# A second attention stage with routing: GpSimd's order of work within each head's step

## What was changed

GpSimd's routing piece for head h, called after the whole step before, is now called inside the step, between the copy of the next head's matrix and the split of the next head's values. The two inverse pieces move from heads 4 and 7 to heads 5 and 8; as they now come one split earlier within their step, each is one split and one matrix copy later in GpSimd's order than before. The other pieces keep their head number. The last sequence's routing, which has no head steps beside it, is called as before (`route_alone`). No other engine's program changes.

```diff
                 def step(b, h, nxt, last, this, older):
                     if nxt:
                         load_head(*before(b, h, -1))
+                    if this and not (isinstance(b, int) and b == 0):
+                        route(b - 1, h)
+                    if nxt:
                         split_values(*before(b, h, -1))
 
                 def route(g, h):
                     if h == 2:
                         bias_x2T(g)
-                    if h == 4:
+                    if h == 5:
                         inverse(g, 0)
-                    if h == 7:
+                    if h == 8:
                         inverse(g, 1)
                     if h == 10:
                         make_rows(g)
...
                         scatter(g, range(3, 6))
                     if h == 15:
                         scatter(g, range(6, 8))
+
+                def route_alone(g, h):
+                    if isinstance(g, int) and g == NG - 1:
+                        route(g, h)
                 load_head(0, 0)
                 split_values(0, 0)
-                steps(step, route)(pool)
+                steps(step, route_alone)(pool)
```

## The program it belongs to

```python
y = jnp.einsum('bnd,hde->bhne', x, Wkqv) + bkqv[None, :, None, :]
k, q, v = y[..., :Dm], y[..., Dm:2 * Dm], y[..., 2 * Dm:]
A = jnp.einsum('bhnd,bhmd->bhnm', q, k) / jnp.sqrt(jnp.float32(Dm))
A = jax.nn.softmax(jnp.where(mask[None, None], A, -jnp.inf), axis=-1)
sa = jnp.einsum('bhnm,bhmd->bnhd', A, v).reshape(Bm, Nm, Dm)
x = _layernorm(x + sa @ Wp + bp)
...
d2 = |x|^2 + |centroid|^2 - 2 * (x @ centroid.T)
w, sel = jax.lax.top_k(jnp.sqrt(jnp.maximum(d2, 1e-12)), 2)   # the two experts of a token
```

## The kernel as it stood

| | before |
|---|---|
| median of 3 runs | 2636.83 us (2634.38 to 2637.87) |
| the profiled execution | 2637.61 us, span 2635.8 us |
| TensorE (PE) busy | 2196.4 us, 83% |
| VectorE (DVE) busy | 1826.1 us, 69% |
| ScalarE (ACT) busy | 1578.3 us, 60% |
| GpSimd (POOL) busy | 1093.1 us, 41% |

### Its profile

One profiled execution on the slowest core, in us unless ns is written; L12 is line 12 of the kernel. 1 busy time (PEld: TensorE's weight loads), 2 busy tenths in 40 slices (PEclk: granted clock), 3 DMA queues, 4 the chain that ended last, 5 costly groups with the idle time before them and its releaser, 6 DMA issues. The chain is left out here.

```text
span 2635.8 us, 65692 instructions
## 1 busy us (share of the span) xinstructions
PE 2196.4 (83%) x16512; PEld 1627.7 (62%) x16513; DVE 1826.1 (69%) x6004; ACT 1578.3 (60%) x4002; POOL 1093.1 (41%) x2301
## 2 busy tenths in 40 slices
PE   5999999997988888888888888798798894799970
PEld 3777776765756555555555565565565563799970
DVE  6888888844867677676676676676676674466658
ACT  2555555554866566566566575575575672566665
POOL 5666666642233333333333333333333334455542
PEclk9999999988999999999999999999999997899995
DMA  1000000001000000000000000000200000122225
GB/s 31 25 24 20 22 24 24 24 11 45 2 10 9 9 7 9 9 7 8 10 7 6 13 4 9 13 4 9 85 4 9 11 7 23 53 60 59 60 72 160
DMA packets 79511, 65.69 MB, mean 25 GB/s; under 512 B 10220, under 2 KB 74360, under 8 KB 78858
## 3 DMA queue, kind: packets, MB, share of 16 engines
q1 hardware_dynamic: 70652, 46.75, 6.0%
q0 software_dynamic: 8704, 17.39, 2.0%
HBM read 33.61 MB, written 22.62 MB: 21 GB/s over the span
## 5 line engine op out<-in xcount | busy, mean ns | idle before, releaser
L1336 DVE SCALAR_TENSOR_TENSOR restT<-ps_t,leadT 128x512 f16<-128x512 f32 (+1 forms) x768 | 459.1, 598 | 150.3 <-ACT leadT L1270 77.9
L1270 ACT ACTIVATE leadT<-ps_t 128x512 f16<-128x512 f32 (+1 forms) x768 | 400.9, 522 | 211.3 <-PE ps_t L1136 210.4
L1119 PE MATMUL ps_s<-xT_all,qm 128*128 (+2 forms) x1024 | 495.5, 566 | 2.1 <-ACT qm L1251 0.8
L1136 PEld LDWEIGHTS ps_t<-ident,p 128*128 128x128 f32 x2560 | 329.6, 145 | 237.9 <-issue 170.8
L1110 PE MATMUL ps_qm<-xT_all,m_head 128*128 (+1 forms) x512 | 292.0, 654 | 209.0 <-POOL m_head L977 208.7
L1136 PE MATMUL ps_t<-ident,p 128*128 128x128 f32 x2560 | 420.8, 280 | 16.6 <-DVE restT L1336 15.8
L989 POOL CAST v_parts<-v_all 128x36 bf16 (+1 forms) x256 | 57.3, 224 | 906.0 <-PE ps_o L1150 906.0
L1326 DVE CUSTOM_DVE_ANT_0 ps_s<-ps_s,mask 128x512 f32<-128x512 f32 (+1 forms) x512 | 320.1, 625 | 68.4 <-PE ps_s L1119 63.8
L1326 DVE CUSTOM_DVE_ANT_0 ps_low<-ps_low,mask 128x256 f32<-128x256 f32 (+1 forms) x512 | 175.3, 384 | 275.4 <-PE ps_low L1119 266.0
L1261 ACT ACTIVATE p<-ps_s,neg_max 128x512 f32<-128x512 f32 (+1 forms) x512 | 323.9, 633 | 65.2 <-DVE neg_max L1326 55.4
L1251 ACT ACTIVATE qm<-ps_qm,mb_all 128x512 f32<-128x512 f32 x256 | 176.1, 688 | 296.8 <-PE ps_qm L1110 296.8
(11 more groups left out here) (228 smaller groups left out, 4383.7 us busy)
## 6 DMA issues: line engine op xcount, KB each, us to landing
row_in<-rows_dram SPq DMA_DIRECT2D x136, 64.5 KB, 1.8
y<-results SPq DMA_DIRECT2D x32, 256.0 KB, 3.3
xT<-in_xT SPq DMA_DIRECT2D x32, 128.0 KB, 2.1
xres<-in_xT SPq DMA_DIRECT2D x32, 128.0 KB, 2.1
xT_all<-x2T SPq DMA_DIRECT2D x32, 128.0 KB, 2.0
x_all<-rows SPq DMA_DIRECT2D x16, 256.0 KB, 2.6
out_x<-x SPq DMA_DIRECT2D x16, 256.0 KB, 2.2
xT_all<-in_wide SPq DMA_DIRECT2D x1, 2760.0 KB
```

The lines of the kernel that those rows point to most:

```text
L1119: mm = pe.matmul(ps_s[n], qm[j][:, n * P:(n + 1) * P], xT_all[:, bass.ds(b * S, (n + 1) * P)], start=True, stop=True)
L1136: mm = pe.transpose(ps_t[g][:, at + n * P:at + (n + 1) * P], probs[i][:, n * P:(n + 1) * P], ident[:, :])
L1270: act.activation(leadT[j][g][:, :], ps_t[g][:, 0:width[g]], ACT.Copy, scale=RAISE)\
L1336: dve.scalar_tensor_tensor(out=restT[j][g][:, :], in0=ps_t[g][:, 0:width[g]], scalar=RAISE, in1=leadT[j][g][:, :], op0=ALU.mult, op1=ALU.s ...
```

## Timing with the edit

Faster: a run takes 9.4% less time than it did.

The changed kernel took 2390.76 us (median of 4 runs, 2383.26 to 2397.16) against 2637.35 us of the kernel before beside it. The ratio is 0.9059, with a 95% interval of 0.9019 to 0.9099: 247 us, or 9.4%, faster. The profiled execution has a span of 2394.7 us.

What follows compares the result with a forecast made beforehand. TensorE was taken to bound the steps of heads, held up by GpSimd where routing comes in. Savings of 5.2 and 12.7 us, 17.9 us a sequence, times 15 gave 268 us; less some 20, 2636.8 - 250 = 2387 us, range 2355 to 2440.

Steps and rivals of the forecast that it cites:

- The main cause: Steps of heads: TensorE waits 181.3 us in 1300 us for m_head, behind GpSimd's routing pieces; the change moves these off the path.
- The pieces fit into GpSimd's wait: Steps with bias, rows piece or inverses: about 0.8 us each and 1.8 us each vanish, together 5.2 us a sequence.
- The scatters do not fit wholly: Three scatter steps: 5.9, 5.9 and 4.9 us in place of 10.4, 10.2 and 8.8, 12.7 us saved a sequence.
- The clock: Scatter steps: at granted clock 0.81 to 0.84 TensorE's work takes 6.2 to 6.75 us, not 4.7; included in the 12.7 us.
- What was taken off: Whole kernel: some 20 us off the 268 us sum, as VectorE, busy 4.1 to 4.3 us a step, and new short waits show next.
- The other side: Routing steps: early scatters hold back splits, weighted values come late, 1 us a sequence more, 2652 us; chance of slower 0.02.

## Afterwards

### Why the prediction was right

**The main cause.** GpSimd copies the next head's matrix for TensorE. Before, it did a routing piece between the split of the values, which can only begin at the end of TensorE's step, and that copy, so TensorE stood still until the piece was done: 208.7 us of waits for the matrix, and slow matmuls behind the long ones. With the piece behind the copy and ahead of the split, they were 15.8 us, and the time fell by 247 us. That it was the lateness of the matrix, and not the order by itself, was shown by a kernel with the old order that copied the matrix two heads ahead into four buffers: 2367.0 us against 2631.0 us.

**The pieces fit into GpSimd's wait.** The prediction said that the bias, rows and inverse pieces would vanish from the path, for 5.2 us a sequence. With these moved alone the kernel took 2544.2 us, 87 us less, or 5.8 us a sequence of 15. An inverse step went from 6.8 to 4.8 us. Right, and a little more than the sum had. (In GpSimd's order each inverse comes one matrix copy later than before and no split later: it stood between a split and the next copy, and now stands behind that copy.)

**The scatters do not fit wholly.** The prediction took 5.9 us for GpSimd's turn with three scatters; it is 5.74 us in the trace after. It expected the three steps with scatters to last 16.7 us in place of 29.4 us, 12.7 us saved a sequence. With the scatters moved alone the kernel took 2471.2 us, 160 us less, or 10.7 us a sequence. This is the term that was too large. In the trace after, the three steps last 17.6 us, and the one ahead of them, in which the first scatters now run, grew by 0.6 us. The term missed the turn of the loop over the sequences, which falls in the last of these steps. There VectorE begins its next work late, in the kernel before (first line) and in the kernel after (second line); the third line is TensorE in the kernel after:

```profile
1602.29 0.69 DVE L1336 SCALAR_TENSOR_TENSOR restT<-ps_t,leadT 128x512 f16<-128x512 f32 x1 [2.63 <-issue]
```
```profile
1292.46 0.69 DVE L1343 SCALAR_TENSOR_TENSOR restT<-ps_t,leadT 128x512 f16<-128x512 f32 x1 [3.04 <-issue]
```
```profile
1293.21 0.44 PE L1143 MATMUL ps_t<-ident,p 128*128 128x128 f32 x2 [1.45 <-DVE restT L1343]
```

After the change VectorE stood for 3.0 us in which nothing that the profile shows held it, and TensorE's transposes waited 1.5 us for it. Over the kernel these stalls come to 32.6 us before and 33.5 us after, 12 times each, as often as the loop turns. The prediction put the 8.8 us of that step down to scatters and a low clock alone. Expected at 4.9 us, the step took 7.2 us. No run took the loop's turn away, so its share of the 7.2 us is read from these rows and not measured.

**The clock.** The prediction counted TensorE's slow matmuls after the long waits as part of the gain. They are: among the head steps its busy time fell by 62.6 of the 247.3 us. With the scatters moved alone it fell by 55.2 us, as the granted clock rose from 0.96 to 1.00, and its idle time by 109.1 us; the waits alone would have left 2522 us, and the kernel took 2471 us. The other 7 us of busy time may be partly apparent: the profile models a matmul's end, and shows the query product right after a wait as 1.12 us instead of 1.02 us, at full clock.

**What was taken off.** From a sum of 268 us, the prediction took off some 20 us for new short waits and for VectorE. The measured 247 us are 21 us less than the sum. That the two agree so closely is luck in good part. By the parts measured alone, the scatters gave 30 us less than their term (2.0 us in each of 15 sequences), where the trace shows the loop's turn, and the small pieces gave 9 us more than theirs (0.6 us in each). That GpSimd is full in the scatter steps was in the sum already. New waits for VectorE did come, but were small: TensorE's waits for VectorE's rest split, the costliest group on the page, rose from 15.8 to 22.9 us over the kernel. That VectorE's load would bind next was not shown: its busy time did not rise, and with the matrix two heads ahead the steps became shorter still with the same work on it. The Trainium skill (GPSIMD Engine Reference, Key points) says that GpSimd shares its SBUF interfaces with VectorE, with contention for VectorE instructions that have two SBUF inputs or run in a 2-port mode. No cost of that kind shows here: VectorE's busy time among the head steps was 1077.3 us before and 1067.5 us after. The rest split, which took 598 ns on average before and after, reads one input from PSUM and one from SBUF, so its time does not test this.

**The other side.** The feared case, that late splits would hold back the weighted values, did not come. Splits start right behind the scatters without a pause, and TensorE shows no wait for them.

### What to carry to other kernels

Where an in-order engine serves another with a small, urgent piece and also has a long piece that can wait, look at what the urgent piece stands behind: the engine's low busy share (41% here) says nothing of it, the wait list does. Put the long piece into the engine's own wait, and if memory allows add a buffer so that the urgent piece is made a step earlier: here 1 KB more for each partition gave more (264 us) than the new order (247 us), and left nothing measurable for the order to give. Count a long wait of TensorE with the slow matmuls behind it, and look for the loop's turn before putting a long step down to the work inside it.

### What the runs showed of the hardware

A wait of 3.9 us was followed by 2.9 us of matmuls at a granted clock of 0.51, in which a query product took 2.08 us instead of 1.02 us; waits of 1.8 us left the clock at 1.00. With the small pieces moved and the scatters left, the same three scatters cost 10.9 us in one step, at a mean clock of 0.69, while a step of the same kernel with three scatters took only 8.8 us:

```profile
1258.30:1267.10 8.80, 5.61 (x41) 3.39 (x41) 4.03 (x14) 3.63 (x9) 4.12 (x9) 0.93 0.07 23
```

TensorE was idle for 3.9 us in the first and for 3.2 us in the second, and the rest of the difference, 6.99 against 5.61 us of busy time, is how much of its work ran at the lower level. So a wait has no fixed price. One scatter of 128 rows kept GpSimd itself for 0.96 to 1.09 us, with 0.3 to 0.5 us more ahead of it, and three in a row took 4.1 us of its time in the kernel after. And at each turn of the sequence loop VectorE stood for 2.6 to 3.0 us, in the kernels before and after alike, with no wait on another engine; what it does in that time was not tested.
